# A graph layer and a state-space block on one core: LayerNorm's rows by ScalarE, output rows summed in the bank by an identity product

## What was changed

The four rows of the second LayerNorm are computed by ScalarE as `rstd * x - mean * rstd`, for which GpSimd makes `shift` in three more operations (`-0.5 * mean`, times `rstd`, doubled). TensorE adds `xo` into the open bank by a product with the identity ahead of the output products, and ScalarE evacuates the bank into `xo`. The tables move the LayerNorm rows and their turn by a few units.

```diff
--- before.py
+++ after.py
@@ -77,7 +77,7 @@
 Y_AT = [[65, 68, 71, 74], [0, 3, 6, 9]]
 OUT_AT = [[77, 84], [13, 20]]
 GT_AT = [94, 116]
-XLN_AT = [1, 2]
+XLN_AT = [3, 4]
 DT_HIGH_AT = [5, 8, 12, 16]
 IN_AT = [9, 17, 25, 35, 45, 53, 60, 67]
 CONV_AT = [27, 37, 47, 55, 63, 70, 77, 84]
@@ -97,7 +97,7 @@
 
 X1_AT = [100, 101, 102, 103, 122, 123, 124, 125]
 RSTD_AT = 1
-LN_AT = [2, 3]
+LN_AT = [3, 4, 5, 6]
 XO_AT = 60
 
 
@@ -220,6 +220,7 @@
         mv = sb("mv", TB, 2)
         st = sb("st", TB, 6)
         rstd = sb("rstd", TB)
+        shift = sb("shift", TB)
         xlnT = sb("xlnT", 2 * FT, T)
         xo = sb("xo", 2, TB, C)
         upre = sb("upre", T)
@@ -472,7 +473,13 @@
 
             def rstd_of(c):
                 pool.wait_ge(var_ready, c + 1)
+                nc.gpsimd.tensor_tensor(shift[:], mhalf[:], mv[:, :, 0], ALU.mult)
                 nc.gpsimd.tensor_tensor(rstd[:], mv[:, :, 1], mhalf[:], ALU.pow).then_inc(rstd_ready, 1)
+                pool.wait_ge(rstd_ready, 3 * c + 1)
+                nc.gpsimd.tensor_tensor(shift[:], shift[:], rstd[:], ALU.mult).then_inc(rstd_ready, 1)
+                pool.wait_ge(rstd_ready, 3 * c + 2)
+
+                nc.gpsimd.tensor_tensor(shift[:], shift[:], shift[:], ALU.add).then_inc(rstd_ready, 1)
 
             def start_out(k):
 
@@ -601,6 +608,12 @@
                 nc.scalar.activation(gT[:, :, h * HALF:(h + 1) * HALF], bank_g[:].rearrange("p (f t) -> p f t", f=FT),
                                      ACT.Copy).then_inc(g_taken, 1)
 
+            def xln(k, b):
+
+                act.wait_ge(rstd_ready, 3 * (k + 1))
+                nc.scalar.activation(xin[:, b, :], x1[:, b, :], ACT.Identity, bias=shift[:, b:b + 1],
+                                     scale=rstd[:, b:b + 1]).then_inc(xln_ready, 1)
+
             def xln_out(k, f):
                 src = take()
                 nc.scalar.activation(xlnT[:, bass.ds((k % 2) * FT + f, 1), :].rearrange("p o t -> p (o t)"), src[:],
@@ -680,6 +693,12 @@
                 nc.scalar.activation(yT[:, g, :, q * P:(q + 1) * P], src[:].rearrange("p (b c) -> p b c", b=TB),
                                      ACT.Copy).then_inc(a_free, 1)
 
+            def rows_out(k, h, use):
+
+                act.wait_ge(d_full, use + 1)
+                nc.scalar.activation(xo[:, bass.ds(k % 2, 1), 2 * h:2 * h + 2, :].rearrange("p o b c -> p (o b c)"), bank_d[0][:],
+                                     ACT.Copy).then_inc(d_free, 1)
+
             def decay_of(k, g, s, q):
                 unit = (g * NS + s) * G + q
                 act.wait_ge(scanned, k * UNITS + unit + 1 - DEC_SLOTS + SCAN_FREE)
@@ -695,6 +714,10 @@
             def beside(k, x, first, last, pre):
 
                 y = x - ACT_LAG
+                for g in range(NG):
+                    for h in range(TB // 2):
+                        if y == OUT_AT[g][h] + 4 and not (g and first):
+                            rows_out(k - g, h, d_use(k, g, TB + h, first, last))
                 if y in DT_HIGH_AT:
                     if y == DT_HIGH_AT[0]:
                         log_tables()
@@ -718,6 +741,8 @@
                     return
                 if y in (GNN_AT[NJ - 1], GNN_AT[-1]) and pre:
                     gnn_out(k + 2, 0 if y == GNN_AT[NJ - 1] else 1)
+                if x in LN_AT:
+                    xln(k + 1, LN_AT.index(x))
                 if y in XLN_AT:
                     xln_out(k + 1, XLN_AT.index(y))
                 if y - 1 in IN_AT:
@@ -766,6 +791,8 @@
             gnn_out_first(1)
             for i in range(FOLDS_FIRST):
                 fold_out(i)
+            for b in range(TB):
+                xln(0, b)
             for f in range(FT):
                 xln_out(0, f)
             for i in range(CT - 2):
@@ -796,6 +823,8 @@
                 me.leave(NCH - 3)
             chunk(NCH - 2, pre=False)
             chunk(NCH - 1, last=True)
+            for h in range(TB // 2):
+                rows_out(NCH - 1, h, d_use(NCH - 1, 0, D_GROUP - 1, False, True) + TB + h + 1)
 
         @block.tensor
         def _(pe):
@@ -979,15 +1008,20 @@
                     mm = nc.tensor.transpose(dst[:, q * P:(q + 1) * P], yT[:, g, b, q * P:(q + 1) * P], ident[:])
                 mm.then_inc(d_full, 1)
 
-            def out_product(g, b, half):
+            def out_product(k, g, b, half):
 
                 if b % 2 == 0 and half == 0:
                     fill_d()
                     pe.wait_ge(d_free, d.value() - 1 + D_BANKS)
+                    if b == 0 and g == 0:
+                        pe.wait_ge(xo_ready, (k + 1) * TB)
                 dst = bank_d[(d.n - 1) % D_BANKS]
+                if half == 0:
+                    nc.tensor.matmul(dst[:, (b % 2) * C:(b % 2 + 1) * C], ident[:],
+                                     xo[:, bass.ds(k % 2, 1), b, :].rearrange("p o c -> p (o c)"), start=True, stop=False)
                 for q in (2 * half, 2 * half + 1):
                     mm = nc.tensor.matmul(dst[:, (b % 2) * C:(b % 2 + 1) * C], zs[:, q, b * P:(b + 1) * P], wout_c[:, g * G + q, :],
-                                          start=(q == 0), stop=(q == G - 1))
+                                          start=False, stop=(q == G - 1))
                 if b % 2 and half:
                     mm.then_inc(d_full, 1)
 
@@ -999,7 +1033,7 @@
                     for h in range(TB // 2):
                         if 0 <= x - OUT_AT[g][h] < 4 and not (g and first):
                             piece = x - OUT_AT[g][h]
-                            out_product(g, 2 * h + piece // 2, piece % 2)
+                            out_product(k - g, g, 2 * h + piece // 2, piece % 2)
                 if x in GT_AT and pre and not last:
                     gnn_turn(k + 2, GT_AT.index(x))
                 if x in DT_HIGH_AT:
@@ -1086,7 +1120,7 @@
                 turn_y(NCH - 1, 1, b)
             for b in range(TB):
                 for half in range(2):
-                    out_product(1, b, half)
+                    out_product(NCH - 1, 1, b, half)
 
         @block.vector
         def _(dve):
@@ -1173,12 +1207,6 @@
                 dve.wait_ge(dve_self, me.next())
                 nc.vector.tensor_scalar(mv[:, last, 1:2], mv[:, last, 1:2], EPS, None, ALU.add).then_inc(var_ready, 1)
 
-            def xln(k, h):
-                dve.wait_ge(rstd_ready, k + 1)
-                for b in (2 * h, 2 * h + 1):
-                    nc.vector.tensor_scalar(xin[:, b, :], x1[:, b, :], mv[:, b, 0:1], rstd[:, b:b + 1],
-                                            ALU.subtract, ALU.mult).then_inc(xln_ready, 1)
-
             def scan(k, g, s, q, first):
                 unit = (g * NS + s) * G + q
                 if q == 0:
@@ -1208,14 +1236,6 @@
                 part = zs[:, :, b * P:(b + 1) * P]
                 nc.vector.tensor_tensor(part, src[:].rearrange("p (q t) -> p q t", q=G), part, ALU.mult).then_inc(d_free, 1)
 
-            def add_out(k, h):
-                if h == 0:
-                    dve.wait_ge(xo_ready, (k + 1) * TB)
-                src = take()
-                pair = slice(2 * h, 2 * h + 2)
-                acc = xo[:, bass.ds(k % 2, 1), pair, :].rearrange("p o b c -> p (o b) c")
-                nc.vector.tensor_tensor(acc, src[:].rearrange("p (b c) -> p b c", b=2), acc, ALU.add).then_inc(d_free, 1)
-
             def beside(k, x, first, last, pre):
 
                 for g in range(NG):
@@ -1225,11 +1245,10 @@
                         gate(k - g, g, Y_AT[g].index(x - ADD_LAG - 1), last and not g)
                     for h in range(TB // 2):
                         if x == OUT_AT[g][h] + 3 + ADD_LAG + 1:
-                            add_out(k - g, h)
+
+                            d.next()
                 if last:
                     return
-                if x in LN_AT:
-                    xln(k + 1, LN_AT.index(x))
                 if x in X1_AT and pre:
                     i = X1_AT.index(x)
                     if i == 0:
@@ -1256,8 +1275,6 @@
                 for part in range(4):
                     x1_part(0, h, part)
             variance()
-            for h in range(TB // 2):
-                xln(0, h)
             dve.wait_ge(xo_ready, TB)
             for h in range(TB // 2):
                 for part in range(4):
@@ -1276,8 +1293,6 @@
                 add_up(NCH - 1, n, None)
             for b in range(TB):
                 gate(NCH - 1, 1, b, last=True)
-            for h in range(TB // 2):
-                add_out(NCH - 1, h)
 
 
 INPUTS = ("adj", "adjT", "x", "gnn_w", "gnn_b", "wfc1", "bfc1", "winT", "conv_w", "conv_b", "wxT", "wdtT", "b_dt",
```

## The program it belongs to

```python
def gnn(x, adj, W, b):
    a = adj + eye(N)
    d = sum(a, axis=1) ** -0.5
    return relu(((d[:, None] * a * d[None, :]) @ x) @ W.T + b)

def mamba(x):                      # 1024 channels, 16 states, convolution of 4 taps
    u, z = split(x @ W_in.T)
    u = silu(conv(u) + conv_b)
    dt, B, C = split(u @ W_xproj.T)
    delta = softplus(dt @ W_dt.T + b_dt)
    h[t] = exp(delta[t] * A) * h[t-1] + delta[t] * u[t] * B[t]     # over all 4096 rows
    y = sum_s h[t] * C[t] + u * D
    return (y * silu(z)) @ W_out.T

def ffn(x):
    return mamba(x @ W_fc1.T + b_fc1) @ W_fc2.T + b_fc2

x = x + gnn(layernorm(x), adj)
x = x + ffn(layernorm(x))
```

## Where the time went without the edit

| | |
|---|---|
| time of three executions | 2448.09, 2450.77, 2454.28 us; median 2450.77 |
| the profiled execution | 2450.73 us, span 2448.9 us |
| granted TensorE clock over the span | 0.893 |
| busy: VectorE | 2217.1 us (91%) |
| busy: TensorE products, weight loads | 1934.2 us (79%), 1238.8 us (51%) |
| busy: GpSimd | 1676.1 us (68%) |
| busy: ScalarE | 1303.5 us (53%) |
| scan, VectorE, L1190 | 1024 of 1277 ns |
| sum into `yT`, VectorE, L1200 | 1024 of 729 ns |
| sum into `xo`, VectorE, L1217 | 32 of 688 ns (median) |
| output product, TensorE, 128x256, L989 | 512 of 402 ns |
| evacuation of 128x512 by ScalarE, L680 | 585 ns |

### Profiler output for the unedited kernel

One profiled execution on the slowest core, in us unless ns is written; L12 is line 12 of the kernel. 1 busy time (PEld: TensorE's weight loads), 2 busy tenths in 40 slices (PEclk: granted clock), 3 DMA queues, 4 the chain that ended last, 5 costly groups with the idle time before them and its releaser, 6 DMA issues.

```text
span 2448.9 us, 39321 instructions
## 1 busy us (share of the span) xinstructions
PE 1934.2 (79%) x9000; PEld 1238.8 (51%) x9000; DVE 2217.1 (91%) x2548; ACT 1303.5 (53%) x2300; POOL 1676.1 (68%) x1394
## 2 busy tenths in 40 slices
PE   6988766898698869986989688976988676767666
PEld 5544424564466545653655355644665343434444
DVE  5677418999999999999999999999999999999997
ACT  0111246656565657556665666565656575556442
POOL 1111128878787778868887878786877788788763
PEclk9999978999899979997999889997999798877667
DMA  8999674771468235742676248714682045111110
GB/s 311 386 394 411 217 184 121 199 197 47 135 178 220 74 112 157 212 126 65 169 201 163 62 134 215 193 46 130 181 220 75 31 105 128 53 31 44 35 35 13
DMA packets 235418, 367.94 MB, mean 150 GB/s; under 512 B 27520, under 2 KB 147968, under 8 KB 230560
## 3 DMA queue, kind: packets, MB, share of 16 engines
q1 hardware_dynamic: 221088, 344.00, 47.7%
q10 hardware_dynamic: 14080, 21.24, 2.5%
HBM read 339.70 MB, written 25.44 MB: 149 GB/s over the span
## 4 chain that ended last, share of the span: by engine, by line
issue 44%; POOL 40%; DVE 7%; PE 4%; DMA 2%; POOLq 2%; ACT 1%; SPq 0%; DVEq 0%; ACTq 0%
POOL big L505 31%; DVE yT L1200 3%; POOL big L495 3%; POOL big L488 3%; DVE big L1190 3%; PE bank_t L972 1%; POOLq L504 1%; POOL xo L482 1%; POOL dinv L468 1%; POOL big L490 1%; PE bank_a L943 1%; DMA yT<-pre_scratch 1%; PE bank_d L989 1%; DMA pre_scratch<-big 1%; DMA big<-pre_scratch 1%
## 5 line engine op out<-in xcount | busy, mean ns | idle before, releaser
L505 POOL TENSOR_TENSOR big<-big,bcast 128x512 f32<-128x512 f32 x1024 | 1298.7, 1279 | 410.0 <-DVE big L1190 408.8
L1190 DVE TENSOR_TENSOR_SCAN big<-decay,state,big 128x512 f32<-128x512 f32 x1024 | 1307.7, 1277 | 70.7 <-ACT decay L686 56.2
L686 ACT ACTIVATE decay<-big,amat 128x512 f32<-128x512 f32 x1024 | 704.2, 690 | 793.7 <-DVE big L1190 791.2
L972 PE MATMUL bank_t<-ident,big 128*128 128x128 f32 x4096 | 743.6, 311 | 418.6 <-DVE yT L1200 396.9
L972 PEld LDWEIGHTS bank_t<-ident,big 128*128 128x128 f32 x4096 | 511.0, 156 | 884.7 <-DVE yT L1200 697.3
L1200 DVE SCALAR_TENSOR_TENSOR yT<-bank_t,ccol,yT 128x512 f32<-128x512 f32 x1024 | 746.6, 729 | 3.1 <-PE bank_t L972 1.9
L893 PE MATMUL bank_g<-adj_r,big 128*128 128x256 f32 x1536 | 393.1, 391 | 0.0
L893 PEld LDWEIGHTS bank_g<-adj_r,big 128*128 128x128 f32 x1536 | 283.3, 197 | 54.9 <-issue 27.1
L918 PE MATMUL bank_a<-xlnT,win_c 128*128 (+1 forms) x512 | 285.2, 645 | 4.9 <-ACT big L626 3.8
L495 POOL TENSOR_TENSOR big<-big,th 128x512 f32<-128x512 f32 x128 | 164.0, 1282 | 48.6 <-ACT th L628 48.6
L467 POOL TENSOR_TENSOR ud<-ud,mhalf 128x1 f32<-128x1 f32 x32 | 17.6, 551 | 228.2 <-DVE ud L1130 228.2
(11 more groups left out here) (104 smaller groups left out, 1544.4 us busy)
## 6 DMA issues: line engine op xcount, KB each, us to landing
big<-in_adj SPq DMA_DIRECT2D x32, 2048.0 KB, 9.3
bcast<-b_scratch SPq DMA_DIRECT2D x256, 256.0 KB, 3.6
taps<-pre_scratch SPq DMA_DIRECT2D x228, 256.0 KB, 5.1
adj_r<-in_adjT SPq DMA_DIRECT2D x384, 128.0 KB, 3.0
big<-xw_scratch SPq DMA_DIRECT2D x384, 128.0 KB, 3.7
pre_scratch<-upre ACTq DMA_DIRECT2D x56, 256.0 KB, 5.4
adj_r<-in_adjT SPq DMA_DIRECT2D x32, 256.0 KB, 8.3
taps<-in_adjT SPq DMA_DIRECT2D x32, 256.0 KB, 9.3
```

What stands on the lines that cost most here:

```text
L505: nc.gpsimd.tensor_tensor(drive[:, unit % DRV_SLOTS, :], du[:, g * G + q, :], bcast[:, s % B_SLOTS, :], ALU.mult).then_inc(drive_ready, 1)
L686: nc.scalar.activation(decay[unit % DEC_SLOTS][:], delta[:, g * G + q, :], ACT.Exp, scale=amat[:, g * G + q, s:s + 1]).then_inc(decay_read ...
L972: mm = nc.tensor.transpose(bank_t[b % T_BANKS][:, q * P:(q + 1) * P], hbuf[:, s % 2, q, b * P:(b + 1) * P], ident[:])
L1190: nc.vector.tensor_tensor_scan(hbuf[:, s % 2, q, :], decay[unit % DEC_SLOTS][:], drive[:, unit % DRV_SLOTS, :], state[:, s, g * G + q:g * ...
```

## Expected

VectorE was taken to set the pace, busy 252.4 of 258 us in the steady chunks. Savings of 36 us less 15 us of costs left 21 us, so 2430 us, between 2414 and 2447 us.

## On the chip

The kernel now needs 0.79% more time.

| | before | after |
|---|---|---|
| median | 2450.85 us (11 runs, 2442.62 to 2455.20) | 2468.18 us (11 runs, 2460.73 to 2480.11) |
| profiled execution, span | 2450.73, 2448.9 us | 2473.99, 2472.1 us |
| ratio to before | | 1.0079, 95% interval 1.0065 to 1.0093 |
| granted TensorE clock | 0.893 | 0.892 |

The change makes the kernel 17.3 us slower (2468.18 less 2450.85). The forecast was 2430 us.

A forecast was written before the change was run, and what follows sets the result against it.

The forecast's parts named there:

- The saving: VectorE: 0.6 us for each LayerNorm row and output sum taken off it, together 36 us.
- GpSimd: Three more small operations in front of a waiting scan, 0.3 to 0.5 us each: 1.2 us in each of 7 chunks, 8 us.
- the waits for ScalarE and TensorE: VectorE's waits, 22.3 us for ScalarE and 8.2 us for TensorE over 1,700 us, grow by 6 us in all.
- The LayerNorm rows: 28 in the chunks save VectorE 17 us, 4 ahead about 1 us net; ScalarE's rows take some 0.4 us.
- TensorE's added work: 64 identity products at 402 ns, 26 us, mostly in TensorE's idle time.
- The end: The kernel's tail pays 1 us for identity products.
- The way to the other side: Late ScalarE evacuation stalls TensorE, delaying turns and decays; 6 us a chunk with GpSimd's cost, 2462 us; slower 0.06.

The follow-up runs named there:

- the LayerNorm part alone: The kernel before with only ScalarE's LayerNorm rows, GpSimd's shift and the moved unit numbers; VectorE still adds output rows: 2454.58 us, 1.0015 of before.
- both edits: The kernel after with group 1's first output rows evacuated one unit earlier and the 64 identity products left out: 2441.41 us, 0.9962 of before.
- the output part alone: The kernel before with only the identity products and ScalarE's evacuation; LayerNorm still by VectorE: 2482.71 us, 1.0143 of before.

## Looking back

### Why the prediction was wrong

**Main cause.** The kernel became slower because its single output bank, which VectorE used to empty, is now emptied by a row that stands in ScalarE's queue behind four softplus operations, a table load of 1.28 us and a decay. TensorE, in order, stood 17.8 us over the kernel in front of that bank, its turns came late, and VectorE, which sets the pace, waited for them: the units 24 to 27 of the chunks, where this happens, became 24.6 us longer. With that one evacuation moved a unit earlier and nothing else, the kernel took 2444.25 us against 2468.18, TensorE's stop fell to 0.8 us, and the loss of 3.14 us a chunk at units 24 to 27 shrank to 1.16 us.

**The saving: right at seven of eight rows.** I took 0.6 us for each row taken off VectorE. Four LayerNorm rows brought 2.37 us at units 2 and 3, and three of the four output sums of a chunk 0.6 us each at their own place, 4.2 us a chunk; at the fourth, units 92 to 96, no saving is seen.

**GpSimd: too high.** I charged 1.2 us a chunk, 8 us in all, for three more small operations in front of a waiting scan, at 0.3 to 0.5 us each. They take 0.20 us each, and VectorE's waits for GpSimd went from 3.8 to 4.1 us over 1,700 us. The first unit of chunks 1 to 5 is 0.51 us longer on average, but not in chunks 1 and 6, which have the three operations too and aren't entered by a jump.

**The step that failed: the waits for ScalarE and TensorE.** I let VectorE's waits for these two grow by "6 us in all". Those for TensorE went from 9.2 us (8.2 at scans, 1.0 at sums) to 37.5 us, and those for ScalarE from 22.3 to 28.2 us, 34 us together over 1,700 us: more than the saving of some 27 us in the same time. I had judged room by the average of a chunk, where ScalarE was busy 156 of 258 us. At the very unit where the row was put it had none: 2.6 us of softplus, 1.28 of table load and the decays against a unit of about 1.83 us. The LayerNorm rows on ScalarE were also longer than my 0.4 us, 0.59 us each.

**TensorE's added work: mis-sized, and "mostly in its idle time" only in part.** I took 64 products at 402 ns, 26 us. In the trace each of these float32 products stands as two instructions, 128 in all at 435 ns, busy for 44.8 us. Leaving them out of the changed kernel brought 16.8 us; leaving them out of the one with the earlier evacuation, 2.8 us, which is inside the noise. Behind the late evacuation they made TensorE later still, 6.6 us over the kernel at units 24 to 27 and nothing there once the bank came free in time; at units 80 to 96 they cost 9 to 10 us in either case. That the second omission shows so little is made at the chunks' ends, by rows of another kind (below).

**The LayerNorm rows were partly slack.** Alone, that part took 2454.58 us, 1.0015 of before. At the start of chunks 2 to 5 TensorE's jump back to its loop's head lasts 3.3 to 3.9 us, in the kernel before too. There the second pair of rows kept VectorE at work meanwhile; without it VectorE waits for the turns, 1.25 us a chunk at units 4 to 7. In chunks 1 and 6, which no jump precedes, these units lose under 0.2 us. More goes at the chunk's end, below.

**The end.** I took 1 us; from the last scan to the end it is 29.1 us against 27.0, so 2.1 us.

**The way to the other side was named.** It had TensorE stalled behind an evacuation late in ScalarE's queue, at 2462 us, 6 us below what was measured. It got 0.06 as its chance; the unit numbers in the diff and one look at ScalarE's timeline at units 24 and 25 would have shown it, since the row lands right behind a table load. Its mechanism was right. That its price came so near is in part luck: the 6 us a chunk included GpSimd's 1.2 us, which did not appear, and of the 6.6 us that the losing units add up to in a chunk 3.14 are at this place.

**What stays open.** With the earlier evacuation and without the products the kernel is still 14 us or so above 2427 us, where adding up the two gains would put it. About half of that is made at units 24 to 27, where the two are one cost, and half at the chunks' ends. The rows that are left against before are 1.08 us a chunk at ScalarE's busy units, 0.96 us at units 4 to 7 and 1.38 us at 97 to 127; no run takes these away one by one. A second bank for the output wasn't tried: the eight are all in use.

### What to carry to other kernels

When an evacuation moves to another engine, what counts is what stands in front of it in that engine's queue at that place, not how busy the engine is on average; and the engine that wants the bank again pays, with all that is in order behind it. Read the stretch at the new place before the move: here a move by one unit of 1.83 us, from behind a table load to ahead of it, brought 24 us in the medians, some 17 of them at that place. A row taken off the engine that sets the pace is a gain only where no other engine was using its time. And when two variants are compared, line up their units: a part of each difference here was made at places that neither edit had touched.

### What the runs showed of the hardware

**Beside GpSimd's work a VectorE row that reads two SBUF tensors can take 0.47 or 2.8 us.** The rows that scale the graph product and add its bias (`x1 * dinv + gnn_b`, 128x256) before and after, durations in ns as min/median/max:

```profile
L1150 DVE SCALAR_TENSOR_TENSOR x<-x,dinv,gnn_b x32: 471/484/2856, 277.3 to 1916.8; 128x256 f32<-128x256 f32 x32
```

```profile
L1184 DVE SCALAR_TENSOR_TENSOR x<-x,dinv,gnn_b x32: 471/1070/2727, 278.1 to 1932.8; 128x256 f32<-128x256 f32 x32
```

Nothing about the instruction changed, but its median doubled, and its mean went from 890 to 1000 ns. With the next row, `max(x1, 0) + x`, these rows last 5.9 us a chunk before, 7.0 after and 7.5 with the LayerNorm part alone, as units 97 to 127 get longer by 0.93 and 1.59 us. It goes by steps: the three such rows at units 123 and 124 last 2.65 us in four of five chunks before, 4.4 us in four of five after and 4.4 to 4.6 us in all five with the LayerNorm part alone, and units 111 to 126 last 35.5 us with the short ones and 37.3 to 37.6 us with the long ones. With the evacuation earlier they are short in four of five chunks, with both edits long in all five, so this is what the ends of the chunks add to one comparison and take from the other. What sets the step in a chunk isn't shown. The timeline after has a pair of them beside GpSimd's work:

```profile
1397.79 2.50 POOL L512 TENSOR_TENSOR big<-big,bcast 128x512 f32<-128x512 f32 x2
...
1398.97 3.01 DVE L1184 SCALAR_TENSOR_TENSOR x<-x,dinv,gnn_b 128x256 f32<-128x256 f32 x2
1400.24 1.45 POOL L502 TENSOR_TENSOR big<-big,th 128x512 f32<-128x512 f32 x1
```

Two rows of 0.47 us take 3.01 us. The Trainium skill, "SBUF — State Buffer", § SBUF: two separate sides, says that VectorE and GpSimd share one pair of ports as an exclusive lock, taken also by a VectorE operation with two SBUF inputs against a GpSimd operation that reads SBUF, and that the loser blocks fully. The trace agrees with it: `x1` and `gnn_b` both lie in SBUF, while the scans, which read one SBUF tensor and take their decay from PSUM, stand beside GpSimd's operations all through a chunk and last 1.25 to 1.29 us each, 1024 times. No run here removed GpSimd's work to show it by itself.

**At a loop's head the engines stand for some 3 us, and one small change of code adds 2.5 us.** Besides TensorE's branch of 3.3 to 3.9 us, VectorE's next instruction in its sequencer comes 3.1 us after its branch in the kernel before (1403.32 to 1406.42 us), 3.3 us after it in the changed one (1409.65 to 1412.99) and 3.1 and 3.2 us with either part alone. Two instructions that are already under way cover most of it, and VectorE waits for 1.1 to 1.7 us in these two kernels, which the profile puts down to TensorE or GpSimd; at the first scan of chunks 1 and 6, which no jump precedes, it doesn't wait. With the output part alone a second stretch without an instruction follows, 1420.33 to 1422.74 us, and with the LayerNorm part alone too, 1412.28 to 1414.79 us, a few instructions later; these are the waits that end on "issue", up to 4.0 and 1.6 us. Before and after have no second one there, though their loops do the same work but for a few instructions. The Trainium skill, "Runtime: NRT & Kernel Launch", § Instruction fetch mechanics, says that a taken branch to a target outside the loaded window has to fetch it before it can go on. That would fit the place of these waits; that it is the cause is argued and not shown.

**TensorE starts each chunk at half the clock.** The granted clock is 0.50 of full speed, 1.2 of 2.4 GHz, across the starts of chunks 1 to 6, in the kernel before and in the changed one. At the start of chunk 4, before, then after, columns: from and to, length, then TensorE, weight loads, VectorE, ScalarE and GpSimd, the clock, the DMA share and GB/s:

```profile
1418.00:1422.00 4.00, 4.00 (x18) 3.49 (x17) 3.99 (x5) 1.85 (x4) 2.87 (x3) 0.59 0.08 18
1422.00:1426.00 4.00, 4.00 (x31) 3.67 (x30) 3.61 (x5) 1.53 (x3) 2.23 (x2) 1.00 0.52 161
```

```profile
1422.00:1426.00 4.00, 2.16 (x9) 2.10 (x10) 3.12 (x5) 2.04 (x4) 2.63 (x3) 0.50 0.02 4
1426.00:1430.00 4.00, 4.00 (x15) 3.23 (x14) 2.52 (x5) 0.69 (x1) 1.26 (x1) 0.56 0.22 66
```

It rose in a stretch in which TensorE was busy throughout, 4.00 of 4.00 us, and was 1.00 in the changed kernel from 1430 us on. Until then four turns took 1.06 to 1.12 us, afterwards 0.60 to 0.66 us. So the turns that VectorE waits for at units 4 to 7 are the slow ones. The clock alone doesn't bring the loss there: chunks 1 and 6 of the changed kernel start at 0.50 too, and these units take as long in them as before. How much it adds in the other chunks no run separates.
